# Six of the sixteen convolution tiles are projected once with channels on the partitions, their taps applied on ScalarE and VectorE and the result turned back; the core's own tiles are convolved last

## The diff under test

The convolution keeps the ten tiles 4, 5, 6, 7, 0, 1, 11, 15, 2 and 3. For the six tiles 8, 9, 10 and 12, 13, 14 the program makes four units, one for each half of the channels and each group of three tiles. A unit is one product of 3 matmuls, with the weights stationary and 3 x 132 tokens moving, so that the channels come out on the partitions. ScalarE writes the first tap with the bias, VectorE adds the other three taps in three dependent operations, ScalarE takes the silu, and TensorE turns the blocks back by transposes, from which VectorE writes the weighted tiles. The own tiles move behind everything else and are read from a copy, hO. The skip term x * D is added into the masked matrix on GpSimd. Several preparations of constants and low parts move from VectorE to GpSimd. One more weight, wxT, is loaded. Cut to its core:

```diff
-PAIRS = [(4, 5), (6, 7), (0, 1), (8, 9), (2, 3), (12, 13), (10, 11), (14, 15)]
+PAIRS = [(4, 5), (6, 7), (0, 1), (11, 15)]
+UNITS = [(k, g) for g in (2, 3) for k in range(2)]
+UB = 3
...
 gpsimd
+            pool.tensor_tensor(WxU[:, LO, :], wxT[:, :], WxU[:, HI, :].bitcast(F32), ALU.subtract).then_inc(wxu_made, 1)
...
+            for half in range(2):
+                r = slice(half * CH, (half + 1) * CH)
+                pool.tensor_copy(eye[r, :], ident[r, r])
+                pool.tensor_copy(after_half[r, r], after[r, r])
...
+            pool.wait_ge(wBC_hi, 1)
+            pool.tensor_tensor(wB[:, LO, :], wzbc[:, WB:WB + H * DS], wB[:, HI, :].bitcast(F32),
+                               ALU.subtract).then_inc(wBC_made, 1)
...
+            pool.tensor_copy(hO[:, :, PAD, :], hP[:, :, PAD, TOK:].bitcast(F32))
...
+                pool.tensor_tensor(M[:, g, :, :].rearrange("p a l -> p (a l)"), M[:, g, :, :].rearrange("p a l -> p (a l)"),
+                                   eyeD[:, g].rearrange("p t k l -> p (t k l)"), ALU.add).then_inc(W_ready, 1)
...
 scalar
+            act.wait_ge(wx_in, 32)
+            copy(WxU[:, HI, :], wxT[:, :], wxu_hi)
...
+            rounded_taps(0)
+            normalized(range(6, 8), 1)
+            act.wait_ge(hT_psum, 1)
+            copy(hP[:, HI, PAD, :], pT[0][:, :], h0_hi, col("gin"))
             rounded(1)
+            rounded_taps(1)
...
             rounded(3)
+            act.wait_ge(wzbc_in, 16)
+            copy(wB[:, HI, :], wzbc[:, WB:WB + H * DS], wBC_hi)
+            first_tap(0)
+            first_tap(1)
+            act.wait_ge(side_in, SIDE)
+            act.wait_ge(brow_zero, 1)
+            copy(brow[0:1, :], bias[:, :], brow_hi)
+            act.wait_ge(res_ready, 1)
+            beside(own_tiles, half_tiles(PAD)[:, :, NB:, :], range(PAD), taps_beside)
+            first_tap(2)
             for g in range(2):
                 act.wait_ge(diff_psum, g + 1)
                 act.activation(M[:, g, :, :].rearrange("p a l -> p (a l)"), pT[g][:, :], ACT.Exp).then_inc(M_exp, 1)
...
 vector
+            def unit_taps(n):
+                k, g = UNITS[n]
+                for tap in range(1, TAPS):
+                    at = COLS["taps"][0] + tap * KI + k
+                    if tap == 1:
+                        dve.wait_ge(u_first, n + 1)
+                    ins = dve.scalar_tensor_tensor(acc(g)[:, k, :, :], unit_bank(n)[:, :, 1 + tap:1 + tap + P], cols[:, at:at + 1],
+                                                   acc(g)[:, k, :, :], ALU.mult, ALU.add)
+                    if tap < PAD:
+                        link(ins)
+                ins.then_inc(u_done, 1)
...
+            biased(2)
+            unit_taps(0)
+            unit_taps(1)
+            dve.wait_ge(brow_hi, 1)
+            dve.tensor_tensor(brow[32:33, :], bias[:, :], brow[0:1, :].bitcast(F32), ALU.subtract).then_inc(brow_made, 1)
...
             steps_in(WHOLE, (dt_psum, NG - 1), dt_z)
+            unit_taps(2)
             log_rates(WHOLE, dt_ln, la_ready)
             ...
+            unit_taps(3)
...
+            weighted(0)
+            weighted(1)
+            weighted(2)
+            weighted_unit(0)
+            weighted_unit(1)
+            weighted(3)
+            weigh(0)
+            weigh(1)
+            weighted_unit(2)
+            weighted_unit(3)
...
 tensor
+            def unit(n):
+                ...
+                product(unit_bank(n), lambda a: WxU[:, a, k * P:(k + 1) * P],
+                        lambda a: hT[:, a, 0:UB, at:at + TAPS + P]).then_inc(u_psum, 1)
+            def turned_unit(n):
+                ...
+                for b in range(UB):
+                    ins = turned(turned_bank[n][:, b * P:(b + 1) * P], acc(g)[:, k, b, :])
+                ins.then_inc(r_psum, 1)
...
-            keep_busy(5, ident[:, :], ident[:, :])
+            keep_busy(3, ident[:, :], ident[:, :])
...
-            conv_tile(2, 1, group=2)
+            conv(2, 1)
+            unit(0)
+            (step sizes of tiles 8 to 11)
+            unit(1)
+            (step sizes of tiles 12 to 15)
+            unit(2)
             (differences for M; B projection, which waits for M_exp; sums, which wait for la_ready)
-            project(wC, wC_made, CT_psum, BT_ready)
-            conv(4)
-            gather(0)
-            gather(1)
-            conv(5)
-            gather(2)
+            unit(3)
+            project(wC, 1, bc_ready)
+            conv(3, 0, biased=True)
+            gather(PAIRS[0])
+            gather(PAIRS[1])
+            gather(PAIRS[2])
+            conv(3, 1, biased=True)
+            turned_unit(0)
             (G)
-            gather(3)
-            gather(5)
-            conv(6)
-            pe.wait_ge(W_ready, 1)
+            turned_unit(1)
+            pe.wait_ge(weighed, 1)
             (gate projection)
+            gather(range(8, 8 + UB))
+            turned_unit(2)
+            turned_unit(3)
+            conv_tile(OWN_T, own_bank[0][:, 0:DI], biased=True).then_inc(x_psum, 1)
+            gather((*range(12, 12 + UB), *PAIRS[3]), last=True)
+            conv_tile(OWN_T + 1, own_bank[1][:, 0:DI], biased=True).then_inc(x_psum, 1)
             state(0)
-            conv_tile(LAST, 0)
-            gather(6)
-            conv_tile(LAST, 1)
             own_sums(0)
-            gather(7)
+            state(1)
             inter(0)
-            state(1)
             own_sums(1)
```

More of the change, by code:

```diff
@@ L52, in _spans @@
     return at
-NCOL = _spans(COLS, (("gin", 1), ("gout", KI), ("bdt", KI), ("wdt", KI * H), ("gub", 2 * E), ("rwT", E), ("qkb", 2), ("taps", KI * TAPS)))
+NCOL = _spans(COLS, (("gin", 1), ("gout", KI), ("bdt", KI), ("wdt", KI * H), ("gub", 2 * E), ("rwT", E), ("qkb", 2), ("taps", KI * TAPS), ("cvb", KI)))
 NROW = _spans(ROWS, (("alog", H), ("dskip", H), ("lsc", AH), ("hsc", AH)))
 NBIAS = _spans(BIAS, (("conv", DI), ("q", DM), ("k", DM), ("v", DM), ("att", DM), ("rb", E)))
-OWN_PAIR = 4
-PAIRS = [(4, 5), (6, 7), (0, 1), (8, 9), (2, 3), (12, 13), (10, 11), (14, 15)]
-PREFIX_PAIRS = [p for p in PAIRS if p[0] != OWN_T]
+PAIRS = [(4, 5), (6, 7), (0, 1), (11, 15)]
+STRIDE = [1, 1, 1, 4]
+UNITS = [(k, g) for g in (2, 3) for k in range(2)]
+UB = 3
 NQ = E // 2
@@ L173, in hybrid_layer @@
         sz = sb("sz", [P, NOWN, DI])
-        xD = sb("xD", [P, NOWN, DI])
+        t1 = sb("t1", [P, NOWN, DI])
+        WxU = sb("WxU", [P, 2, DI], F32R)
+        hO = sb("hO", [P, 2, TAPS, TOK], F32R)
+        eye = sb("eye", [P, CH])
         e2 = sb("e2", [P, NOWN, DI])
@@ L220, in hybrid_layer, with acc, unit_bank @@
         hP = wgu[:, :, :, :].rearrange("p a (t e) f -> p a t (e f)", t=TAPS)
-        base, base2, yi = (x[:, 4 * g:4 * g + 4, :].rearrange("p (t k) c -> p t (k c)", t=NOWN) for g in (1, 2, 3))
+        wx, wxT = y[:, 0, :].rearrange("p (k c) -> p k c", k=KI), y[:, 1, :]
+        bias = Zs[0:1, :, :, :].rearrange("p k b c -> p (k b c)")[:, 0:NBIAS]
+        sel_r = hT[0:2 * E, HI, :, :].rearrange("p b l -> p (b l)")[:, 0:E * P].rearrange("p (e l) -> p e l", e=E)
+        yi = xs[:, OWN_T:OWN_T + NOWN, :]
+        eyeD = Sb[:, :, :, :, :].rearrange("p k b g d -> p (k b g d)").rearrange("p (g t k l) -> p g t k l", g=2, t=NOWN, k=NPAIR)
+        def acc(g):
+            return xc[:, 4 * g:4 * g + UB, :].rearrange("p b c -> p (b c)").rearrange("p (k b l) -> p k b l", k=KI, b=UB)
+        def unit_bank(n):
+            return pX[n % 3][:, 0:UB * (TAPS + P)].rearrange("p (b l) -> p b l", b=UB)
         wC = A2[:, :, :, :, :, :].rearrange("p a g t k l -> p a (g t k l)")[:, :, 0:H * DS]
@@ L266, in tokens @@
         def tokens(a, i, tap):
+            if i < OWN_T:
+                return hP[:, a, tap, i * P:(i + 1) * P]
             if i < 4:
-                return hP[:, a, tap, i * P:(i + 1) * P]
+                return hO[:, a, tap, (i - OWN_T) * P:(i - OWN_T + 1) * P]
             j, b = divmod(i - 4, NB)
@@ L278, in half_tiles, with own_tiles, pair @@
             return hP[:, :, tap, :].rearrange("p a (r l) -> p a r l", l=CH)
-        def conv_bank(n):
-            return pX[n % 3]
-        last_bank = [pX[1], pX[0]]
+        def own_tiles(tap):
+            return hO[:, :, tap, :].rearrange("p a (r l) -> p a r l", l=CH)
+        def pair(tile, n):
+            a, z = PAIRS[n]
+            return tile[:, a:z + 1:STRIDE[n], :]
+        conv_bank = [pX[0], pX[1], pX[2], pX[1]]
+        own_bank = [pX[0], pX[1]]
+        turned_bank = [pX[2], pX[0], pX[1], pX[2]]
         intra_bank = [pT[1], pX[1]]
@@ L380, in _ @@
             for tile, op, pattern, mult in ((after, ALU.is_gt, [[-1, P]], 1), (upto_half, ALU.is_ge, [[1, P]], -1)):
-                pool.affine_select(out=tile[:, :], in_=ones[:, :], compare_op=op, fill=0.0, base=0,
-                                   pattern=pattern, channel_multiplier=mult)
+                ins = pool.affine_select(out=tile[:, :], in_=ones[:, :], compare_op=op, fill=0.0, base=0,
```

(136 more changed lines are left out.)

207 lines of the change are left out of this document (83 added, 124 removed).

## The program it belongs to

```python
h = _rms(hidden, g_in)                              # hidden is layer-normed before
z, x, Bf, Cf, dt_raw = split(h @ W_in.T)            # 256, 256, 512, 512, 8
xc = conv_general_dilated(xt, conv_w, (1,), [(3, 0)], feature_group_count=256)   # 4 taps for each channel
x = silu(transpose(xc + conv_b))
dt_h = softplus((dt_raw @ W_dt.T + b_dt).reshape(B, S, 8, 32).mean(-1))
...                                                 # M, Mlast, tdec from cumulative sums of dt_h * A
G = einsum('bclhn,bcshn->bchls', Cck, Bck)
intra = einsum('bchls,bcshd->bclhd', G * M, xck)
states = einsum('bchs,bcshn,bcshd->bchdn', Mlast, Bck, xck)
...                                                 # scan over the chunks gives h0
inter = exp(lcs)[..., None] * einsum('bclhn,cbhdn->bclhd', Cck, h0)
y = (intra + inter) + x_h * D
y = _rms(y * silu(z), g_out)
return residual + y @ W_out.T
```

## Baseline

| | us |
|---|---|
| median of 3 runs | 125.9 (125.7 to 126.41) |
| the profiled execution | 126.3 |
| its span on the slowest core | 124.5 |
| spans of the eight cores | 120.4 to 124.5 |
| TensorE busy | 111.3 (89%) |
| VectorE busy | 74.9 (60%) |
| ScalarE busy | 53.2 (43%) |
| GpSimd busy | 34.8 (28%) |

### Profiler output for the unedited kernel

One profiled execution on the slowest core, in us unless ns is written; L12 is line 12 of the kernel. 1 busy time (PEld: TensorE's weight loads), 2 busy tenths in 40 slices (PEclk: granted clock), 3 DMA queues, 4 the chain that ended last, 5 costly groups with the idle time before them and its releaser, 6 DMA issues. The chain is left out here.

```text
span 124.5 us, 2400 instructions; the slowest of 8 cores (120.4 to 124.5 us)
## 1 busy us (share of the span) xinstructions
PE 111.3 (89%) x918; PEld 102.5 (82%) x918; DVE 74.9 (60%) x225; ACT 53.2 (43%) x122; POOL 34.8 (28%) x60
## 2 busy tenths in 40 slices
PE   0069899998999999999998889999999999799992
PEld 0059799996999998998875779889899998799991
DVE  0149289769392927525577748796455835465972
ACT  0441769642458932227144429670261001159500
POOL 6353034794920040003811500120303121101100
PEclk9999999999999999999999999999997569999999
DMA  2788991000000000000000000000000000000001
GB/s 56 106 243 211 315 311 51 0 0 0 3 5 0 0 0 5 0 0 0 5 0 3 0 5 0 0 0 3 5 0 0 0 0 0 0 5 0 0 0 42
DMA packets 2221, 4.28 MB, mean 34 GB/s; under 512 B 521, under 2 KB 1185, under 8 KB 2082
## 3 DMA queue, kind: packets, MB, share of 16 engines
q1 hardware_dynamic: 1616, 3.77, 11.1%
q10 hardware_dynamic: 594, 0.36, 1.2%
HBM read 4.00 MB, written 0.13 MB: 33 GB/s over the span
## 5 line engine op out<-in xcount | busy, mean ns | idle before, releaser
L1190 PE MATMUL stateEven<-WxT 128*128 128x256 f32 x88 | 14.8, 330 | 0.0
L1190 PEld LDWEIGHTS stateEven<-WxT 128*128 128x128 f32 x88 | 13.5, 233 | 0.1
L1112 PE MATMUL convA<-WxT,hT 128*128 128x256 f32 x84 | 12.5, 292 | 0.0
L345 POOL TENSOR_TENSOR lr<-lv,minus_half 128x1 f32<-128x1 f32 (+1 forms) x10 | 7.5, 750 | 16.5 <-DVE lv L921 10.7
L1112 PEld LDWEIGHTS convA<-WxT,hT 128*128 128x128 f32 x84 | 10.9, 189 | 0.2
L443 POOL TENSOR_SCALAR xc<-xc 128x512 f32<-128x512 f32 x4 | 2.6, 661 | 20.0 <-ACT xc L643 20.0
L714 DVE BATCH_NORM_STATS2 bst<-x 128x6 f32<-128x128 f32 x16 | 3.5, 280 | 7.3 <-DMA x<-in_x 7.3
L569 ACT ACTIVATE xc<-xc 128x512 f32<-128x512 f32 x7 | 4.2, 624 | 5.6 <-DVE xc L766 5.6
L994 DVE SCALAR_TENSOR_TENSOR xc<-xc,xs 128x512 f32<-128x512 f32 (+1 forms) x10 | 5.7, 585 | 1.2 <-DVE xs L982 0.5
L854 DVE TENSOR_TENSOR xs<-xc,dec 128x512 f32<-128x512 f32 x6 | 4.0, 686 | 3.9 <-ACT xc L569 3.9
L1198 PE MATMUL small<-headmean,cols 128*8 128x4 f32 x4 | 0.2, 166 | 6.0 <-DMA cols<-in_cols 6.0
(11 more groups left out here) (315 smaller groups left out, 295.5 us busy)
## 6 DMA issues: line engine op xcount, KB each, us to landing
x<-in_x SPq DMA_DIRECT2D x4, 256.0 KB, 8.0
gu_raw<-in_gu SPq DMA_DIRECT2D x1, 1024.0 KB, 13.2
wzbc<-in_wzbc SPq DMA_DIRECT2D x1, 640.0 KB, 10.5
wdn<-in_dn SPq DMA_DIRECT2D x1, 512.0 KB
attw<-in_att SPq DMA_DIRECT2D x1, 256.0 KB
wx<-in_wx ACTq DMA_DIRECT2D x1, 128.0 KB, 8.0
conv_bias<-in_bias ACTq DMA_DIRECT2D x1, 128.0 KB, 9.9
WoT<-in_wo SPq DMA_DIRECT2D x1, 128.0 KB
```

The costliest lines, as they stand in the source:

```text
L345: pool.tensor_tensor(dst, src, minus_half[:, 0:n], ALU.pow).then_inc(done[1], 1)
L1112: ins = pe.matmul(dst, left(a), right(b), start=start and n == 0, stop=stop and n == 2, skip_group_check=shared_bank)
L1190: pe.matmul(pZ[0][:, 0:rows.shape[1]], weights, rows, start=True, stop=True)
```

## Expected

TensorE was taken to bound the stage, with a fixed tail. Its work falls about 4 to 4.5 us, three waits return 3 to 4, the start may win half: net about 1.2 faster, 124.7 us, range 122.4 to 127.0.

## Timing with the edit

The kernel now needs 7.8% more time.

| | before | after |
|---|---|---|
| median, us | 125.97 (125.7 to 126.41) | 135.66 (135.23 to 136.18) |
| ratio, 95% interval | | 1.0776 (1.0736 to 1.0816) |
| the profiled execution, us | 126.3 | 135.3 |
| its span on the slowest core, us | 124.5 | 133.6 |
| TensorE busy, us | 111.3 | 112.0 |

The changed kernel is 7.8% slower. Medians are over all executions; some of them run slower as a whole at a lower clock, and a ratio is taken without these, so that the two can differ a little. First the slices of the page after, each 3.3 us, in tenths.

The account below looks back on a forecast made before the run.

Parts of the forecast that it names:

- TensorE's work falls by 4 to 4.5 us: TensorE: six tiles removed save 9.1 us; unit products add 2.4, transposes 2.0, two bias products at most 0.8.
- A unit's taps cost VectorE 1.9 us: VectorE: three dependent taps per unit, each operation of 384 columns about 0.6 us, so 1.9 us a unit.
- The exponentials of M begin near 33 us and the B projection waits over a microsecond: ScalarE's added work delays the exponentials from 30.44 to near 33 us; TensorE's B projection waits over a microsecond.
- The last sum of rates ends near 38 us and TensorE waits about 2 us for it: VectorE: three units and the bias row ahead move its end from 36.5 to near 38 us; TensorE waits about 2.
- The gate projection waits 1 to 2 us for the weighing: TensorE's gate projection waits 1 to 2 us for the weighing, which stands behind two weighted results.
- The three waits give back 3 to 4 us: New TensorE waits at the B projection, the rates and the gate projection together give back 3 to 4 us.
- The tail stays near 8.5 us: Behind the last tile: the tail stays near 8.5 us, as a state product takes the place of the last gather.
- The reordered start may win half a microsecond: Start of the kernel: its new order may gain half a microsecond.
- The strongest way to the other side: VectorE's and ScalarE's queues slip through GpSimd's work; three waits pass 5.5 us, about 127 us; slower by over 0.5%: 0.23.

## Looking back

### Why the prediction was wrong

The forecast was 124.7 us, 1.2 faster; the kernel takes 135.66, 9.7 slower. The main cause has two parts. TensorE, which had run almost without a gap, is made to wait by the queues of ScalarE, VectorE and GpSimd, 7.2 us in four new waits on the slowest core; and in or behind these waits its granted clock falls to half, so that the same products take longer. From the first convolution product to the last output product, in the median core of each profiled execution, in us:

| | before | changed | changed, with 30 dummy products in the waits | changed, queues of the three engines reordered, additional load last |
|---|---|---|---|---|
| length of the stretch | 52.2 | 60.5 | 56.3 | 49.9 |
| TensorE busy | 50.2 | 51.1 | 53.3 | 46.3 |
| TensorE idle | 2.0 | 9.4 | 3.0 | 3.6 |
| granted clock in it | 1.00 | 0.92 | 1.00 | 1.00 |

The changed kernel and the last one do the same work on TensorE; the busy time with the dummies holds them too. So the units take 3.9 us off it (50.2 to 46.3), the lower clock puts 4.8 on again (46.3 to 51.1, in the median core), and the idle time grows by 7.3: together 8.3 us more. With the six tiles still projected by units, the last kernel took 123.93 us against 125.62 before (ratio 0.9809). So the idea saves time, and the loss lies in what was arranged around it.

Point by point:

- **TensorE's work falls by 4 to 4.5 us.** Right in kind and nearly in size: 3.9 in the stretch above, at the full clock. A unit's three products of 396 columns take 0.64 us (0.21 each, 0.20 was predicted). Over the whole span of the changed kernel's slowest core TensorE shows 112.0 us, against 111.3 before, as the same products last longer at half the clock.
- **A unit's taps cost VectorE 1.9 us.** Right: 1.91 to 1.93 everywhere.
- **The exponentials of M begin near 33 us and the B projection waits over a microsecond.** Right in kind: they began at 34.6, 1.6 later than predicted, and the wait is 1.76 us. With the bias row, the own tiles' taps and one first tap moved behind them it was 0.9.
- **The last sum of rates ends near 38 us and TensorE waits about 2 us for it.** This term was mis-sized: it ended at 41.4, and the waits are 3.1 and 0.5 us. Three operations of VectorE of 0.2 to 0.3 us were counted at their length of before, but now GpSimd works beside them: M's product with the triangle comes later than before, and 3.4 us of work are new there (the low part of the C weights and the skip diagonals). They took 0.9 to 1.3, 2.5 us more together, of the 3.4 by which the last sum was late. With that block of GpSimd moved behind the rates they took 0.17 to 0.26 again, the two waits shrank to one of 1.5 us, and the kernel took 132.46 us, 3.2 less. The Trainium skill (SBUF — State Buffer, Who interferes with whom) says that a VectorE instruction with two inputs in SBUF and a GpSimd instruction that reads SBUF contend, as do a VectorE copy in a two-port mode and GpSimd, and that the one issued second is blocked until the first ends. By that rule the trace agrees: the copy of 0.18 us lasts 0.91 and ends with GpSimd's operation, while the taps, with one input in PSUM, keep their 1.9. In which mode the copy ran, no run here shows.
- **The gate projection waits 1 to 2 us for the weighing.** Right: 1.92. With the weighing done two operations earlier the kernel took 133.76 us, 1.9 less.
- **The three waits give back 3 to 4 us.** This failed: they were 7.2 on the slowest core. The three terms as written (over 1, about 2, 1 to 2) add to 4 to 5 already, so the sum was drawn too low as well; with 4 to 5 the same working gives about the time of before.
- **What a wait costs is its length.** This was never written: the sum has no term for the clock, and that is its largest missing piece beside the waits. On all eight cores the granted clock fell to 0.50 in or behind the first two waits, where all had 1.00 before; six products that took 0.96 us took 1.49. With 30 dummy products put into three of the waits, which shortens none of them, seven of eight cores kept 1.00, the stretch in the table fell from 60.5 to 56.3 us, and the kernel took 132.98 us, 2.7 less.
- **The tail stays near 8.5 us.** Right: from the end of the last tile at 67.18 to the last output product at 75.89 are 8.7 us. But what comes behind the layer took longer too: from that product to the end of the span 57.7 us on the slowest core and 55.1 in the median core, against 53.8 in the median core before, again with the clock down (0.91 from 75 to 95 us on six cores, 0.74 on the slowest, where before all eight had 1.00).
- **The reordered start may win half a microsecond.** No gain is seen, and the size is open. The first convolution product began at 16.8 us in the median core, against 16.4 before. But in five more profiled executions with this same start it began at 15.8 to 16.8, and at 15.6 in the kernel with the additional load last, so these differences lie within or near the spread. What the trace does show is that on six of eight cores the composition of the taps waited 0.2 to 2.9 us for the additional weight. How much time this is worth was not measured.
- **The strongest way to the other side**, by which the queues slip further with GpSimd's work beside them and the waits pass 5.5 us, named the right mechanism for the waits and priced it at 127 us. The waits came out 1.7 us above its 5.5, and the clock was not in the sum.

Open: why the clock falls behind the tail in the expert stage, on some or most cores of every changed kernel here and, mostly later in the span, in the kernel before. It was not isolated. In the kernel with the queues reordered and the additional load last it probably costs part of the gain: from 68 to 75 us the slowest core had 0.50 and three others under 1.00 (one core before), and while the last output product began 3.0 us earlier than before in the median core, the time fell by 1.7.

### What to carry to other kernels

Where one engine bounds a stage and another path is put beside it, the work saved on that engine is the easy half of the sum. The other half is a queue-by-queue replay of what else stands ahead of each thing that it waits for, with small operations priced beside whatever GpSimd runs at that moment. A gap in TensorE's row can cost its length and then slow work behind it; a few products without use in the gap show how much is the second, with no edit to the waits.

### What the runs showed of the hardware

- VectorE's operations of 16 to 96 columns, with their operands in SBUF, took 0.9 to 1.3 us where they began beside one of GpSimd's operations of 512 columns (1.0 to 1.3 us each) and ended with it, and 0.16 to 0.27 us otherwise. Taps with one input in PSUM kept their 1.9 us for three.
- At a gap of 1.92 us in TensorE's work the clock fell to 0.50 on five of eight cores, and not on the other three, in the same execution of the same program. On these five the products of the gate projection took 2.07 us in place of 1.13.
- In the kernel with the queues reordered and the additional load last, no gap between 28 and 60 us was longer than 0.9 us, and all eight cores kept 1.00 from 30 to 60 us.
